# A feature-interaction tower: first block gathered by chunks, one joined table, no GpSimd low parts in the first section

## The chip, the cores and the metric

The kernel runs on one core of a Trainium2 chip. Its engines are TensorE (PE in the profile, with PEld for its weight loads), VectorE (DVE), ScalarE (ACT), GpSimd (POOL) and SyncE (SP, which here only issues DMAs). The metric is the device time of one execution in microseconds, as the median of several runs.

## The reference

2048 samples have 39 id features each. Every id picks a row of 16 numbers from the table of its field; the rows form `e` (sample, field, dimension). Three interaction layers follow, each with 128 outputs, then a small dense network:

```python
e = stack([tbl_0[ids[:, 0]], ..., tbl_38[ids[:, 38]]], axis=1)      # (2048, 39, 16)
x0 = xk = e
for W, b in ((w0, b0), (w1, b1), (w2, b2)):                         # W: (39, fields of xk, 128)
    z = relu(einsum('bhd,bkd,hks->bsd', x0, xk, W) + b[None, :, None])
    # layers 0 and 1: the first 64 outputs go on as xk, the other 64 to the result; layer 2: all to the result
h = concatenate([sum of the results over d, dense_ctx], axis=1)     # (2048, 256 + 16)
y = relu(relu(h @ W_top1 + b_top1) @ W_top2 + b_top2) @ W_top3
```

All is fp32.

## The kernel before

**Work.** A block is 128 samples, a chunk 32 samples by 16 dimensions, 512 columns. There are 64 chunks, four to a block. For each chunk a layer is one sum of matmuls over tiles: a tile holds, on 128 partitions, the products of a row of x0 with a row of xk (VectorE, line 498), and its weights are 128 x 128. Layer 0 uses symmetry and has 7 tiles, layers 1 and 2 have 20 each. A tile of layers 1 and 2 takes an x0 row repeated over 64 partitions, which is loaded so from DRAM (`x0_rep`, a ring of 32 tiles); layer 0 takes shifted rows (`shifts`, `own_sb`, `own_last_sb`).

**Kinds of groups.** Tiles go in groups, mostly of two (`GROUPS`). A WHOLE group is multiplied in fp32. A SHARED group is split: ScalarE casts the products to a high part (line 587), GpSimd subtracts it to get a low part (line 385), and TensorE does three faster matmuls a tile (high by high weights, high by low, low by high). An OWN group is split too, with the low part by VectorE. `ORDER` lists the steps of a phase for TensorE.

**Sections.** A phase is one layer of one chunk, written (layer, chunk). The FIRST section has the phases (0,0), (1,0), (0,1), (2,0), (1,1). LOOP runs seven times over eight chunks, with the phases (0,c), (2,c-1), (1,c) of each. LAST has what is left. The top network runs once per eight chunks.

**Embedding.** GpSimd gathers one field of a block at a time (`gather`, line 377), 39 gathers into one of two halves of `emb`. TensorE transposes (`turn`, line 633), ScalarE copies to `x0_sb` (`take_turned`, line 519), SP stores two copies to `x0_dram` (`store_x0`, line 283), and from there all loads of the four chunks come (`load_layer0`, `load_x0`, lines 295 to 321). Columns are ordered half, sample, eighth of the dimensions. All loads are in SP's one queue, in the order of the program; a wait there holds all that follow. Block 0 is gathered ahead of everything; block 1's gathers stand between the low parts of the FIRST section; in the LOOP, `GATHERS_AFTER` says how many gathers of the block after next follow which low part.

**Weights.** Layer 0's weights are the sum of two arrays. The split weights are made once by VectorE (lines 426 to 438) from `raw`, which lies in `x0_rep`. TensorE's matmuls wait for `weights_ready`, and so do the first loads of `x0_rep`.

## Time and profile before

| | |
|---|---|
| median of 3 runs | 2584.62 us (2581.77 to 2587.87) |
| the profiled execution's own time | 2576.55 us |
| its span in the profile | 2574.7 us |
| granted TensorE clock, mean | 0.989 |

The rows come from the profiled execution. The span runs from the first instruction to the last. Times in rows are microseconds from its start; "mean ns" and the like are said where they occur. The clock is given as a share of full speed (2.4 GHz; half is 1.2 GHz).

### The profile page before, as it was taken

How to read it: one execution, taken by the hardware profiler on the slowest of the kernel's cores; microseconds unless marked ns; L12 is line 12 of the kernel's file. 1: busy time of each engine (PE TensorE's matmuls, PEld its weight loads, DVE VectorE, ACT ScalarE, POOL GpSimd, SP SyncE). 2: the span in 40 equal slices, each digit the busy share in tenths (PEclk: the TensorE clock that was granted, in tenths of full speed). 3: DMA queues.
4: the chain of work that ended last, by engine and by line, in shares of the span. 5: the costliest groups of instructions: out<-in, count | busy, mean ns of one | idle time of the engine just before them, and what ended most of it. 6: DMA issues, size and time to landing. Idle time of an engine off the chain costs nothing.

```text
span 2574.7 us, 31595 instructions
## 1 busy us (share of the span) xinstructions
PE 2421.8 (94%) x7776; PEld 1453.2 (56%) x7776; DVE 2075.6 (81%) x1991; ACT 1224.0 (48%) x1433; POOL 1962.4 (76%) x1204
## 2 busy tenths in 40 slices
PE   0689999999999999999999999999999999999998
PEld 0346656555565555555655565555565556566664
DVE  1568888789877898789887888878888788878984
ACT  0335454445545455455554545544544445445552
POOL 6588888688877788688886888868888688866553
PEclk9889999999999999999999999999999999999999
DMA  2988999689896999789896899978999699888980
GB/s 84 225 199 208 215 224 221 151 211 218 210 210 166 216 227 215 163 226 224 213 218 164 216 216 223 209 163 208 218 209 226 147 225 215 210 190 204 226 195 6
DMA packets 293115, 509.62 MB, mean 198 GB/s; under 512 B 34312, under 2 KB 54544, under 8 KB 292640
## 3 DMA queue, kind: packets, MB, share of 16 engines
q1 hardware_dynamic: 272912, 501.99, 81.5%
q0 software_dynamic: 19968, 5.15, 1.8%
q8 instruction: 82, 1.34, 0.2%
q14 instruction: 137, 1.12, 0.2%
q10 hardware_dynamic: 16, 0.01, 0.0%
HBM read 496.79 MB, written 10.23 MB: 197 GB/s over the span
## 4 chain that ended last, share of the span: by engine, by line
POOL 35%; PE 28%; issue 19%; DMA 7%; SPq 6%; DVE 3%; ACT 1%; POOLq 0%; DVEq 0%; ACTq 0%
POOL prod_lo L385 21%; PE acc L679 15%; POOL emb L377 13%; DMA ids_sb<-ids 5%; PE acc L703 4%; PE acc L687 4%; PE acc L689 4%; DVE prod L498 2%; SPq L318 2%; DMA x_rep<-x_dram 1%; SPq L315 1%; SPq L305 1%; SPq L301 1%; DMA x_dram<-h 1%; ACT prod_hi L587 1%
## 5 line engine op out<-in xcount | busy, mean ns | idle before, releaser
L385 POOL TENSOR_TENSOR prod_lo<-prod,prod_hi 128x1024 fp32r<-128x1024 f32 x576 | 1364.5, 2383 | 424.7 <-ACT prod_hi L587 420.2
L498 DVE TENSOR_TENSOR prod<-x,x_rep 128x1024 f32<-128x1024 f32 x1152 | 1337.2, 1217 | 261.7 <-PE acc L689 131.0
L679 PE MATMUL acc<-prod,w_whole 128*128 128x512 f32 x2944 | 1404.1, 597 | 0.3
L587 ACT CAST prod_hi<-prod 128x1024 fp32r<-128x1024 f32 x576 | 603.7, 1048 | 565.5 <-DVE prod L498 386.4
L679 PEld LDWEIGHTS acc<-prod,w_whole 128*128 128x128 f32 x2944 | 559.3, 190 | 415.0 <-issue 343.4
L377 POOL DMA_INDIRECT emb<-tbl,ids_sb x624 | 597.6, 958 | 158.7 <-issue 126.9
L703 PE MATMUL acc<-prod_lo,w_hi 128*128 128x512 f32 x1344 | 656.5, 558 | 49.9 <-POOL prod_lo L385 49.7
L687 PE MATMUL acc<-prod_hi,w_hi 128*128 128x512 f32 x1344 | 606.1, 451 | 38.6 <-ACT prod_hi L587 38.5
L689 PE MATMUL acc<-prod_hi,w_lo 128*128 128x512 f32 x1344 | 533.6, 397 | 0.0
L703 PEld LDWEIGHTS acc<-prod_lo,w_hi 128*128 128x128 f32 x1344 | 252.2, 191 | 315.5 <-issue 215.4
L687 PEld LDWEIGHTS acc<-prod_hi,w_hi 128*128 128x128 f32 x1344 | 254.0, 189 | 151.7 <-issue 64.5
L689 PEld LDWEIGHTS acc<-prod_hi,w_lo 128*128 128x128 f32 x1344 | 254.9, 190 | 92.2 <-issue 40.7
L587 ACT CAST prod_hi<-own_prod 128x1024 fp32r<-128x1024 f32 x192 | 194.9, 1015 | 196.2 <-DVE own_prod L498 104.0
L498 DVE TENSOR_TENSOR own_prod<-x,x_rep 128x1024 f32<-128x1024 f32 x128 | 156.9, 1226 | 76.7 <-DMA x_rep<-x_dram 71.2
L498 DVE TENSOR_TENSOR prod<-x,shifts 128x1024 f32<-128x1024 f32 (+1 forms) x192 | 194.4, 1040 | 4.3 <-issue 1.7
L541 ACT ACTIVATE x<-acc,bias_sb 64x512 f32<-64x512 f32 x128 | 83.1, 649 | 199.6 <-PE acc L679 197.7
L546 ACT ACTIVATE direct<-acc,bias_sb 64x512 f32<-64x512 f32 (+1 forms) x192 | 131.3, 684 | 47.7 <-PE acc L679 44.3
L445 DVE TENSOR_TENSOR prod_lo<-own_prod,prod_hi 128x512 fp32r<-128x512 f32 x192 | 132.1, 688 | 24.2 <-ACT prod_hi L587 21.0
L498 DVE TENSOR_TENSOR own_prod<-spare,shifts 128x1024 f32<-128x1024 f32 x64 | 78.3, 1223 | 89.5 <-DMA shifts<-x_dram 53.4
L448 DVE TENSOR_TENSOR prod_hi<-own_prod,prod_hi 64x512 fp32r<-64x512 f32 (+1 forms) x192 | 132.6, 690 | 2.6
L524 ACT COPY x<-own_sb 128x512 f32<-128x512 f32 x64 | 37.7, 590 | 169.5 <-DVE prod L498 165.2
L542 ACT ACTIVATE x<-acc,bias_sb 64x512 f32<-64x512 f32 x128 | 83.5, 653 | 1.6
(33 smaller groups left out, 564.5 us busy)
## 6 DMA issues: line engine op xcount, KB each, us to landing
x_rep<-x_dram SPq DMA_DIRECT2D x576, 512.0 KB, 14.6
shifts<-x_dram SPq DMA_DIRECT2D x384, 256.0 KB
x_rep<-x_dram SPq DMA_DIRECT2D x64, 384.0 KB
own_last_sb<-x_dram SPq DMA_DIRECT2D x64, 256.0 KB
shifts<-x_dram SPq DMA_DIRECT2D x256, 64.0 KB
own_sb<-x_dram SPq DMA_DIRECT2D x64, 256.0 KB
emb<-tbl,ids_sb POOLq DMA_INDIRECT x624
x_dram<-h SPq DMA_DIRECT2D x32, 312.0 KB
```

The source lines that it names most:

```text
L377: pool.indirect_dma_start(out=emb[:, r, f * DIM:(f + 1) * DIM], out_offset=None, in_=tables[f], in_offset=bass.IndirectOffsetOnAxis(ap=ids ...
L385: nc.gpsimd.tensor_tensor(prod_lo[:, p:p + 2, :], prod[:, p:p + 2, :], prod_hi[:, hi:hi + 2, :].bitcast(f32), ALU.subtract).then_inc(pool_ ...
L445: nc.vector.tensor_tensor(prod_lo[:, p, :], own_prod[:, 0, :], prod_hi[:, hi, :].bitcast(f32), ALU.subtract)
L448: nc.vector.tensor_tensor(prod_hi[at, hi + 1, :], own_prod[at, 1, :], prod_hi[at, hi + 1, :].bitcast(f32), ALU.subtract).then_inc(vector_l ...
L498: nc.vector.tensor_tensor(to, x.unsqueeze(1).to_broadcast([128, n, COLS]), operand, ALU.mult).then_inc(prod_ready, 1)
L542: nc.scalar.activation(x[KEPT:128, :], z[kept, :], ACT.Relu, bias=b[kept, :]).then_inc(ready, 1)
L546: nc.scalar.activation(direct[at, p.chunk % 2, layer // 2, :], z[at, :], ACT.Relu, bias=b[at, :]).then_inc(phase_taken, 1)
L587: nc.scalar.copy(prod_hi[:, hi:hi + 2, :], src).then_inc(hi_ready, 1)
L679: last = nc.tensor.matmul(z, w_whole[:, k, :], prod[:, ring + i, :], start=first and i == 0, stop=final and i == len(g.tiles) - 1)
L687: nc.tensor.matmul(z, w_hi[:, k, :], prod_hi[:, hi + i, :], start=first and i == 0, stop=False)
L689: last = nc.tensor.matmul(z, w_lo[:, k, :], prod_hi[:, hi + i, :], start=False, stop=False)
L703: last = nc.tensor.matmul(z, w_hi[0:rows, k, :], moving, start=False, stop=final and i == len(g.tiles) - 1)
```

## The change

Host side: the 39 tables come as one `table`, with the first row of each field in `row0`; GpSimd adds `row0` to the ids with an integer addition (`find_rows`) before it gathers. The weights of SHARED groups come as `w12_plain`.

Block 0: ids come in by four DMAs as [32 samples x 4 groups of fields, chunk, 10], so that one gather of 128 rows fetches four fields of one chunk of 32 samples. Ten gathers make a chunk (the fortieth field is a zero row number), forty the block. Chunk 0 is transposed, copied and stored at once; chunks 1 to 3 are transposed inside phase (1,0) and stored from there. The store of a chunk is three DMAs in pieces of 32 columns, 128 bytes. VectorE prepares the weights after the ten gathers of chunk 0.

FIRST section: SHARED groups become PLAIN, that is fp32 matmuls with unsplit weights, with no cast and no low part. Block 1's gathers follow block 0's with nothing between.

Everywhere: columns are ordered dimension, sample; `x0_dram` has 64 rows a chunk instead of 78 (the second copy holds 24 fields); one gather of the LOOP moves from behind (0,1) to behind (1,6).

```diff
-GATHERS_AFTER = {(0, 1): 4, (2, 6): 2, (1, 0): 1, (1, 2): 1, (1, 4): 1, (1, 6): 1}
+GATHERS_AFTER = {(0, 1): 3, (2, 6): 2, (1, 0): 1, (1, 2): 1, (1, 4): 1, (1, 6): 2}
+FIRST_GATHERS, FIRST_WIDTH = 10, 10 * DIM
...
-FIRST = Section([(0, 0), (1, 0)] + steps_of([1]))
+FIRST = Section([(0, 0), (1, 0)] + steps_of([1]), plain=True)
+FIRST_TURNS, FIRST_TURNS_AT = {0: 1, 3: 2, 6: 3}, {0: 1, 5: 2, 9: 3}
...
         @block.sync
+            sp.dma_start(first_row0_sb[:], first_row0).then_inc(first_ids_loaded, 16)
+            for f in range(4):
+                none = f == 0
+                sp.dma_start(first_ids[32 * f:32 * (f + 1), :, none:],
+                             ids[0:ROWS, FIRST_GATHERS * f - 1 + none:FIRST_GATHERS * (f + 1) - 1]
+                             .rearrange("(c b) i -> b c i", c=PER_BLOCK)).then_inc(first_ids_loaded, 16)
...
+            def store_first_x0(c):
+                if c < PER_BLOCK - 1:
+                    sp.wait_ge(first_turned_taken, c + 1)
+                    signal = first_stored[c]
+                else:
+                    sp.wait_ge(turned_taken, TURNS)
+                    signal = x0_stored
+                sp.sem_inc(waited, 1)
+                halves = first_x0_sb.rearrange("p c f g b -> p c (f g) b")
+                base = x0_dram[c:c + 1, 0:1, :]
+                for row, p, half, n in ((0, 0, 0, 8), (FIELDS + HALF_GATHERS, 0, 1, 4), (FIELDS + 1, DIM, 0, 1)):
+                    rows = HALF_GATHERS * DIM - p
+                    to = bass.AP(base.tensor, base.offset + row * COLS,
+                                 [[SAMPLES, rows], [HALF_GATHERS * COLS, n], [1, SAMPLES]])
+                    sp.dma_start(to, halves[p:, c, half:half + n, :]).then_inc(signal, 16)
             def load_layer0(section, j, rel):
-                if rel % PER_BLOCK == 0:
+                if section is FIRST:
+                    sp.wait_ge(first_stored[rel], 16 * FIRST_STORES)
+                    sp.sem_inc(waited, 1)
+                elif rel % PER_BLOCK == 0:
...
-            store_x0(0)
+            store_first_x0(0)
             load_layer0(FIRST, None, 0)
             sp.wait_ge(weights_ready, 1)
             for k in range(5):
                 load_x0(FIRST, None, 0, k, None)
+            store_first_x0(1)
             load_layer0(FIRST, None, 1)
             for k in range(3):
                 load_x0(FIRST, None, 1, k, None)
+            store_first_x0(2)
+            store_first_x0(3)
...
         @block.gpsimd
+            def find_rows(r, n):
+                nc.gpsimd.tensor_tensor(ids_sb[:, r, :], ids_sb[:, r, :], row0_sb[:], ALU.add).then_inc(rows_ready, 1)
+                pool.wait_ge(rows_ready, n)
+                pool.sem_inc(pool_waited, 1)
-            for f in range(FIELDS):
-                gather(f, 0)
+            pool.wait_ge(first_ids_loaded, 16 * 5)
+            nc.gpsimd.tensor_tensor(first_ids[:], first_ids[:],
+                                    first_row0_sb[:].unsqueeze(1).to_broadcast([ROWS, PER_BLOCK, FIRST_GATHERS]),
+                                    ALU.add).then_inc(rows_ready, 1)
+            pool.wait_ge(rows_ready, 1)
+            for c in range(PER_BLOCK):
+                for i in range(FIRST_GATHERS):
+                    at = c * FIRST_WIDTH + i * DIM
+                    gather_rows(emb[:, 0, at:at + DIM], first_ids[:, c, i:i + 1],
+                                first_gathered[c] if c < PER_BLOCK - 1 else gathered[0])
             pool.wait_ge(ids_loaded[1], 16)
-            lows = [g for g in FIRST.groups if g.kind == SHARED]
-            for k, g in enumerate(lows):
-                low_part(FIRST, g, Counts(FIRST, None))
-                for f in range(FIELDS * k // len(lows), FIELDS * (k + 1) // len(lows)):
-                    gather(f, 1)
+            find_rows(1, 2)
+            for f in range(FIELDS):
+                gather(f, 1)
...
         @block.vector
             dve.wait_ge(weights_loaded, 16 * N_WEIGHTS)
+            dve.wait_ge(first_gathered[0], FIRST_ROWS)
...
             def reduce_chunk(section, j, rel):
-                    direct[:, rel % 2, :, :].rearrange("p w (h b q) -> p w b h q", h=2, q=DIM // 2),
-                    AX.XY, ALU.add).then_inc(reduced, 1)
+                    direct[:, rel % 2, :, :].rearrange("p w (d b) -> p w b d", d=DIM),
+                    AX.X, ALU.add).then_inc(reduced, 1)
...
         @block.scalar
+            nc.scalar.activation(h2[:, 0, 0:1], bias_sb[:, 0:1], ACT.Relu)
+            take_first_turned(0)
...
+                        if section is FIRST and p.n == 1 and g.i in FIRST_TURNS:
+                            take_first_turned(FIRST_TURNS[g.i])
...
         @block.tensor
+            def turn_first(c):
+                pe.wait_ge(first_gathered[c] if c < PER_BLOCK - 1 else gathered[0], FIRST_ROWS)
+                if c > 0:
+                    pe.wait_ge(first_turned_taken, c)
+                for g in range(2):
+                    at = c * FIRST_WIDTH + g * HALF_GATHERS * DIM
+                    last = nc.tensor.transpose(first_turned[:, g * ROWS:(g + 1) * ROWS],
+                                               emb[:, 0, at:at + HALF_GATHERS * DIM], eye_sb[:])
...
+                        if section is FIRST and p.n == 1 and n in FIRST_TURNS_AT:
+                            turn_first(FIRST_TURNS_AT[n])
+                        if g.kind == PLAIN:
+                            pe.wait_ge(prod_ready, before.groups + g.n + 1)
+                            i = 0 if part == "high" else 1
+                            k = PLAIN_LIST.index((p.layer, g.tiles[i]))
+                            last = nc.tensor.matmul(z, w_plain[:, k, :], prod[:, ring + i, :], start=first, stop=False)
```

## Rows read from the trace of the kernel before

**Rows 1.** The page: busy time per engine; the chain's shares by engine.

```profile
PE 2421.8 (94%) x7776; PEld 1453.2 (56%) x7776; DVE 2075.6 (81%) x1991; ACT 1224.0 (48%) x1433; POOL 1962.4 (76%) x1204
...
POOL 35%; PE 28%; issue 19%; DMA 7%; SPq 6%; DVE 3%; ACT 1%; POOLq 0%; DVEq 0%; ACTq 0%
```

**Rows 2.** Windows: length, busy us of PE, PEld, DVE, ACT, POOL; clock, DMA.

```profile
88.00:165.00 77.00, 57.81 (x151) 32.65 (x152) 50.73 (x49) 26.88 (x31) 63.30 (x48) 0.83 1.00 214
...
200.00:450.00 250.00, 248.40 (x806) 150.29 (x805) 218.64 (x211) 128.08 (x149) 209.30 (x129) 1.00 0.91 217
```

**Rows 3.** Timeline of ScalarE: start, us; outputs taken as phases (0,1), (2,0), (1,1), (2,1), (1,2) end.

```profile
123.70 0.65 ACT L541 ACTIVATE x<-acc,bias_sb 64x512 f32<-64x512 f32 x1
...
148.48 0.69 ACT L546 ACTIVATE direct<-acc,bias_sb 128x512 f32<-128x512 f32 x1 [3.44 <-PE acc L679]
172.17 0.65 ACT L541 ACTIVATE x<-acc,bias_sb 64x512 f32<-64x512 f32 x1 [9.34 <-PE acc L679]
...
193.29 0.68 ACT L546 ACTIVATE direct<-acc,bias_sb 128x512 f32<-128x512 f32 x1
208.53 0.65 ACT L541 ACTIVATE x<-acc,bias_sb 64x512 f32<-64x512 f32 x1 [4.66 <-PE acc L679]
```

**Rows 4.** Waits of TensorE from 165 us on: total, times, longest.

```profile
PE acc L703 <- POOL prod_lo L385: 36.4, 24, 3.9
```

**Rows 5.** The chain that ended last, in order of time: start, us, what.

```profile
0.76 1.75 DMA ids_sb<-ids
...
3.45 1.09 POOL emb L377
...
54.95 2.46 DMA emb<-tbl,ids_sb
57.55 1.06 PE spare L633 x4
...
59.98 1.99 ACT h L519 x2
...
111.64 3.41 PE acc L679 x4
...
116.00 1.72 PE acc L679 x4
```

**Rows 6.** Timeline of SP: start, us until all are issued.

```profile
62.07 0.83 SPq L283 DMA_DIRECT2D x_dram<-h  x2
66.25 0.66 SPq L295 DMA_DIRECT2D own_last_sb<-x_dram  x1
...
74.33 0.64 SPq L315 DMA_DIRECT2D x_rep<-x_dram  x1
```

**Rows 7.** Timeline of VectorE: preparation's first and last; waits for x0_rep.

```profile
13.79 0.56 DVE L426 TENSOR_TENSOR w_whole<-x_rep 128x384 f32<-128x384 f32 x1 [13.79 <-DMA w_whole<-w_whole]
...
20.59 0.42 DVE L438 CAST w_hi<-w_lo 32x128 fp32r<-32x128 f32 x1
...
103.81 1.23 DVE L498 TENSOR_TENSOR own_prod<-x,x_rep 128x1024 f32<-128x1024 f32 x1 [4.04 <-DMA x_rep<-x_dram]
...
153.28 1.23 DVE L498 TENSOR_TENSOR own_prod<-x,x_rep 128x1024 f32<-128x1024 f32 x1 [3.36 <-DMA x_rep<-x_dram]
```

**Rows 8.** Timeline of GpSimd: two gathers at the start; a block's begin in LOOP.

```profile
14.83 2.04 POOL L377 DMA_INDIRECT emb<-tbl,ids_sb  x1 [0.31 <-issue]
17.17 3.79 POOL L377 DMA_INDIRECT emb<-tbl,ids_sb  x1 [0.30 <-issue]
...
626.07 0.96 POOL L377 DMA_INDIRECT emb<-tbl,ids_sb  x1 [2.88 <-DMA ids_sb<-ids]
...
630.79 4.71 POOL L385 TENSOR_TENSOR prod_lo<-prod,prod_hi 128x1024 fp32r<-128x1024 f32 x2
```

**Rows 9.** Timeline of TensorE: its first matmul; two split matmuls in a row.

```profile
76.84 0.77 PE L687 MATMUL acc<-prod_hi,w_hi 128*128 128x512 f32 x1 [17.38 <-ACT prod_hi L587]
...
95.60 0.40 PE L687 MATMUL acc<-prod_hi,w_hi 128*128 128x512 f32 x1
95.83 0.40 PE L689 MATMUL acc<-prod_hi,w_lo 128*128 128x512 f32 x1
```

More of the change, by code:

```diff
@@ L26 @@
 CONTEXT, TOP1, TOP2 = 16, 512, 256
-WHOLE, SHARED, OWN = "whole", "shared", "own"
+WHOLE, SHARED, OWN, PLAIN = "whole", "shared", "own", "plain"
 SHIFTS_0, LAST_0, SHORT_0 = 5, 5, 6
@@ L34 @@
 RING_X = 32
+AGAIN = 24
+X0_ROWS = 1 + FIELDS + AGAIN
 GROUPS = {
@@ L83, with __init__ @@
 class Section:
-    def __init__(self, phases):
+    def __init__(self, phases, plain=False):
         self.phases = []
@@ L104, in __init__ @@
         self.splits, self.shared, self.own, self.steps = s, shared, own, at
-        self.split_groups = [g for g in self.groups if g.kind != WHOLE]
+        self.split_groups = [g for g in self.groups if g.split]
     def find(self, layer, chunk):
@@ L672, in section_matmuls @@
                         first, final = n == 0, n == len(p.order) - 1
-                        ring, hi = 2 * p_slot(section, g), 2 * hi_slot(section, g) if g.kind != WHOLE else None
+                        ring, hi = 2 * p_slot(section, g), 2 * hi_slot(section, g) if g.split else None
                         short = p.layer == 0 and g.kind == OWN
-                        if part == "whole":
+                        if section is FIRST and p.n == 1 and n in FIRST_TURNS_AT:
[5 more added lines that the diff above has]
+                            last = nc.tensor.matmul(z, w_plain[:, k, :], prod[:, ring + i, :], start=first, stop=False)
+                        elif part == "whole":
                             pe.wait_ge(prod_ready, before.groups + g.n + 1)
@@ L752, in pair_indices @@
         put(row, SHORT_0, 32 + row % 8, 16 + row % 32 // 8)
-    order = WHOLES[0] + SPLIT[0]
-    return one[:, order], other[:, order]
+    return one[:, TILES_0], other[:, TILES_0]
 def tile_weights(w, t):
@@ L767 @@
     one, other = pair_indices()
+    starts = np.cumsum([0] + [len(a[f"tbl_{f}"]) for f in range(FIELDS - 1)]).astype(np.int32)
     flat0 = np.concatenate([a["L0_rec_w0"].reshape(FIELDS * FIELDS, SIZE), np.zeros((1, SIZE), np.float32)])
@@ L776 @@
         "ids": a["ids"],
-        **{f"tbl_{f}": a[f"tbl_{f}"] for f in range(FIELDS)},
+        "table": np.concatenate([a[f"tbl_{f}"] for f in range(FIELDS)]),
+        "row0": np.broadcast_to(starts, (ROWS, FIELDS)),
+        "first_row0": np.repeat(np.append(starts[:1], starts).reshape(4, FIRST_GATHERS), SAMPLES, axis=0),
         "w0": flat0[one],
@@ L800 @@
     out = nc.dram_tensor("y", (BATCH, 1), mybir.dt.float32, kind="ExternalOutput").ap()
-    tables = [aps.pop(f"tbl_{f}") for f in range(FIELDS)]
-    build(nc, aps.pop("ids"), tables, **aps, out=out)
+    build(nc, **aps, out=out)
     result = run_bass_kernel_spmd(nc, [arrays], core_ids=[0])
```

186 lines of the change are left out of this document (118 added, 68 removed).

## The prediction, made before the change was run

> **What bounds the kernel now.** I read the busy shares first, then the chain of work that ended last, then windows, and last the first 175 us of each queue. By busy share this is a TensorE kernel, while the chain gives GpSimd the larger share [rows 1]. The windows settle it: from 200 us on TensorE is busy 248 of 250 us, and before 165 us it is not, while the DMA engines are full [rows 2]. So there are two stages. From about 172 us on, TensorE sets the time: one chunk takes 208.53 - 172.17 = 36.4 us, read from the end of one layer-1 phase to the next [rows 3]. There only its few waits can be shortened, of which those on GpSimd's low parts come to 36.4 us over all the rest of the span [rows 4]. Before that the start sets it, and a microsecond saved there is saved for good, if the loop goes on at its own pace.
>
> The start has three parts. First GpSimd issues 39 gathers of block 0 (the first at 3.45, the last at 54.95; less the 3.95 us that two of them took longer [rows 8], 38 steps of 1.25 us), and TensorE, ScalarE and the store follow one behind the other: the first load of chunk 0 goes out at 66.25 us [rows 5, 6]. Then the loads: VectorE waits for the last tiles of chunk 0 until 103.81 and for those of chunk 1 until 153.28 [rows 7]. Third, GpSimd puts 39 gathers of block 1 between the low parts of the phases (1,0), (2,0), (1,1), so that TensorE ends (2,0) at 148.5 and (1,1) at 172.2: 24 us for a phase of layer 1, which takes 208.53 - 193.29 = 15.2 in the loop [rows 3].
>
> **First part: the first load.** Five small id loads replace one. One of them lands 1.75 us after its issue [rows 5], and issues follow one another by 0.42 us, as the two stores' [rows 6], so the fifth lands near 0.76 + 4 x 0.42 + 1.75 = 4.2. Before, the first gather began 0.94 us after the landing. Ahead of it there is now an integer addition of 40 elements with its semaphore. The trace has none; it lies between nothing and the 2.36 us of a 1024-element low part [rows 8], and I take 0.7, since it has one twenty-fifth of the elements and a hand-over. So the first gather begins at 4.2 + 0.9 + 0.7 = 5.9, rounded up. Ten gathers instead of 39: the last begins at 5.9 + 9 x 1.25 = 17.2, lands 2.46 later [rows 5] at 19.7. Two transposes instead of the first four (1.06 us) are 0.6, and the copy of 256 columns is half of the 1.0 us copies, 0.5 [rows 5]; the table load ahead of them moves to a small activation while ScalarE has nothing else to do. The store starts at 20.9. From the first store issue to the first load it took 66.25 - 62.07 = 4.2 us [rows 6]; three stores carry a fifth of the bytes in pieces of 128 bytes, and I take 4.2 again, between 3 and 12 (three times). The first load goes at 25.1: **41 us earlier**.
>
> Weight preparation now waits for the first ten gathers. It took 13.79 to 21.0 [rows 7], 7.2 us, so it ends near 27; TensorE first needs it at 76.84 - 41 = 36 and SP for the first whole-row load at 74.33 - 41 = 33 [rows 6, 9]. It is hidden by 6 us; without this cover it would cost what is over.
>
> Two gathers of before took 2.04 and 3.79 us, not 0.94, and just these ran beside the preparation, whose start is when the weights had landed [rows 7, 8]. The ten gathers that now matter end before the preparation starts, so I charge them nothing; if the slowing came from the loads, they could lose the same 3.95 us, and the sum would be 37 us earlier instead of 41. The Trainium skill (GPSIMD Engine Reference, Specifications) says that GpSimd shares its SBUF interface with VectorE and suffers from VectorE instructions with two SBUF inputs; by that rule, the preparation slows the gathers of chunk 1 instead, and the trace agrees with it: gathers beside the loop's products, which read one operand from PSUM, take 0.96 us [rows 8].
>
> **Second part: the loads of the first section.** A chunk is 9 tiles of 128 x 512 for layer 0 (own_last, own, seven shifts) and 20 for x0_rep. Chunk 0's 29 took 66.25 to 103.81, 1.30 us each with the start from an empty queue; the 38 up to 153.28 (9 and 20 of chunk 1, 9 of chunk 2) took 49.5, 1.30 each too [rows 6, 7]. Since some of the first was start-up (about 3 us, 1.19 without it), I take 1.25, between 1.15 and 1.30. Chunk 0 is complete at 103.8 - 41 = 62.8. The gathers of chunks 1 to 3 end near 5.9 + 40 x 1.25 + 4 = 60 and are under TensorE's phase (1,0).
>
> New waits appear in SP's queue: the store of chunk 1 is issued behind chunk 0's loads, and SP then waits for its landing before it issues any load of chunk 1; behind that wait stand all of chunk 1's loads. The same comes again ahead of chunk 2's layer-0 loads. Each time the queue runs dry: the store, its landing, and the time to the next bytes, which I put at 4 us, the store-to-load time of [rows 6]. (Least 0, if the store overtakes nothing but lands with the loads' tail; most 8.) The last tiles of chunk 1 thus land at 62.8 + 38 x 1.25 + 2 x 4 = 118.3, against 153.28.
>
> **Third part: no low parts by GpSimd.** In the first section 28 tiles (two per layer-0 phase, eight per other phase, two and three phases) go as one fp32 matmul pair. Four such matmuls (two tiles) take 1.72 us at full and 3.41 at half clock [rows 5]; so a tile is 0.86 against three split matmuls at 0.23 [rows 9], 0.70. That is 0.16 x 28 = 4.5 us more for TensorE, up to 9 at half clock. ScalarE's casts and GpSimd's 2.4 us each go away. A phase of 15.2 us becomes 16.5.
>
> TensorE's own pace: first matmul at 36, (0,0) to 46 (seven tiles and their waits at half clock, an estimate), (1,0) to about 74 (tiles land until 62.8), (0,1) from 75 (its loads go out at 64, first matmul 10.6 us later as in [rows 6, 9]) to 83, (2,0) to 101, (1,1) to 117 at best. The loads are later: from the landing at 118.3 there follow the product (1.23 [rows 7]) and a cast of the length of the copies (1.0), 2.2 us, and five fp32 tiles and five split matmuls, 5 x 0.86 + 5 x 0.23 = 5.5 us at full clock and 11 at half; with some of the clock lost in the wait, 8.5. So (1,1) ends at 126.8 instead of 172.2: **45 us earlier**.
>
> **Loop.** Per block GpSimd gets the addition (0.7) and one gather fewer behind the (0,1) low part (1.25), moved behind (1,6), where GpSimd otherwise waits for ScalarE. Where SP's ids come late, GpSimd waits 2.88 us and then issues four gathers before TensorE gets its next low part [rows 8]. So the change takes up to 0.5 us from 14 such places, 7 us; TensorE waits at about half of them, and I take **2 us**. Bounds: 1.05 x 14 = 15 saved if the addition is 0.2 us, 1.15 x 14 = 16 lost if it is 2.4 us. The sums' reduction, 1024 elements like a product (1.23 [rows 7]) and once a chunk, reads other strides; VectorE is busy 219 of 250 us [rows 2], so 31 us in seven chunks cover it, 4.5 a chunk, more than a doubling would take: nothing. The turned copy and the smaller second store of the loop are off TensorE's path: nothing.
>
> **Sum.** 45 + 2 = 47 us. The profiled execution took 2576.55 us (its span 2574.7 and 1.9 around it), so 2529.5. The median of the runs shown is 8.1 above it, so in the measure of the runs I expect 2537.
>
> **Rivals.**
> 1. TensorE, not the loads, ends the first section: the queue doesn't run dry, because SP has the stores out in time and tiles come at 1.15 us. Then (1,1) ends at 117, 55 earlier, and with a loop gain of 5 the time is 2584.6 - 60 = 2525. For it: the DMA engines were full without a gap from 88 to 153 us. Against it: SP's waits stand in order. Chance 0.14.
> 2. The small stores are slow. If each of the three on the path takes 8 us more (12 instead of 4), 24 us are given back: 2561; with one or two of them, 2545 to 2553. For it: each chunk is 1024 pieces where a block was 624. The Trainium skill (DMA: Bandwidth & Descriptors, Specifications) asks for 512 bytes a piece for full rate; at that a store of 0.13 MB would cost as 0.52 MB, less than the 0.64 MB of before, which still gives my 4.2 us. Chance 0.16.
> 3. Slower: the integer addition on GpSimd. It stands in the loop between ids and gathers 14 times, and each microsecond over 1.25 delays a low part. It undoes 45 us from 45 / 14 + 1.25 = 4.5 us on; at 6 us, 14 x 4.75 = 67 are lost and the time is 2606. For it: it is a form the trace doesn't show. Against: a 1024-element subtraction takes 2.36. Chance 0.04.
> 4. The gain is given back, as the loop's first chunks now start with no tiles loaded ahead: the DMA engines are busy for 0.91 of the loop [rows 2], so 30 us of lead take some ten chunks to win back. If TensorE waits for them, most of 47 us is lost: within 5 us of before. Against: chunk 2's rows need be there only 20 us into its phases. Chance 0.03.
>
> The forecast has 0.63. From 2521 (rival 1 and a little more) to 2554 (most of rival 2) no more than 2 in 10 is left out. A measurement of this kernel can tell about 0.2%, 5 us. Faster 0.93, same 0.03, slower 0.04.
>
> **What would show it.** In the profile after: the first load of chunk 0 near 25 us; ten gathers before the first transpose; weight preparation between 20 and 28; SP waiting for the stores twice with DMA idle some 4 us; VectorE's last wait for chunk 1's tiles near 118; the end of (1,1) near 127; then a chunk of 36.4 us and fewer waits on GpSimd. I am wrong if the addition takes over 2 us, if a store takes over 8, or if the loop's chunk changes.

## The result and the profile after

The changed kernel takes 2547.1 us (median, 2541.9 to 2550.7) where the kernel before, timed beside it, takes 2586.2: the ratio is 0.984, with a 95% interval from 0.982 to 0.986. Timed a second time, it gave 2546.7 and 0.984 (0.981 to 0.986). The forecast was 2537, with a range from 2521 to 2554. So some 42 us were gained by the ratio (39 between the two medians) where 47 were forecast. The profiled executions stand 28 us apart (2576.55 and 2548.28), since that of before was quicker than every timed run of it; a second profile of the changed kernel took 2541.59, so two traces of one kernel differ by some 7 us.

The page after, busy time and shares of the chain, beside [rows 1]:

```profile
PE 2432.9 (96%) x7748; PEld 1445.1 (57%) x7748; DVE 2124.7 (83%) x1994; ACT 1192.2 (47%) x1422; POOL 1932.9 (76%) x1208
...
PE 40%; POOL 24%; issue 16%; DMA 7%; SPq 7%; DVE 4%; ACT 1%; POOLq 0%; DVEq 0%; ACTq 0%
```

ScalarE and GpSimd do less, as meant. VectorE does 49 us more, which the forecast took to be covered.

**The start.** The landing of chunk 0's last gather, from the chain that ended last, and SP's timeline, beside [rows 5, 6]:

```profile
17.09 5.46 DMA emb<-table,first_ids
```
```profile
23.81 1.62 SPq L348 DMA_DIRECT2D x_dram<-h  x3
27.26 0.62 SPq L363 DMA_DIRECT2D own_last_sb<-x_dram  x1
...
49.20 9.09 SPq L348 DMA_DIRECT2D x_dram<-h  x3
65.76 0.58 SPq L363 DMA_DIRECT2D own_last_sb<-x_dram  x1
...
79.87 13.89 SPq L348 DMA_DIRECT2D x_dram<-h  x6
95.21 0.59 SPq L363 DMA_DIRECT2D own_last_sb<-x_dram  x1
```

The first load goes out at 27.26 instead of 66.25. Then SP's queue shows the two places that the forecast named: a store is issued behind the loads, and the next load follows 16.6 and 15.3 us after the store's first issue. GpSimd and VectorE, beside [rows 7, 8]:

```profile
4.49 0.26 POOL L476 TENSOR_TENSOR first_ids<-first_ids,first_row_sb 128x40 int32<-128x40 int32 x1 [3.65 <-DMA first_ids<-ids]
5.71 1.10 POOL L450 DMA_INDIRECT emb<-table,first_ids  x1 [0.95 <-POOL first_ids L476]
...
23.33 2.06 POOL L450 DMA_INDIRECT emb<-table,first_ids  x1 [0.30 <-issue]
...
26.95 2.21 POOL L450 DMA_INDIRECT emb<-table,first_ids  x1 [0.30 <-issue]
```
```profile
22.65 0.56 DVE L523 TENSOR_TENSOR w_whole<-x_rep 128x384 f32<-128x384 f32 x1 [22.65 <-DMA emb<-table,first_ids]
...
29.71 0.21 DVE L539 CAST w_hi<-w_lo 32x128 fp32r<-32x128 f32 x1
...
64.84 1.23 DVE L599 TENSOR_TENSOR own_prod<-x,x_rep 128x1024 f32<-128x1024 f32 x1 [3.46 <-DMA x_rep<-x_dram]
...
118.61 1.23 DVE L599 TENSOR_TENSOR own_prod<-x,x_rep 128x1024 f32<-128x1024 f32 x1 [3.44 <-DMA x_rep<-x_dram]
```

The integer addition takes 0.26 us, and the first gather follows 0.95 us behind it. Two gathers take over 2 us, as before, and they moved with the weight preparation, from 14.8 and 17.2 to 23.3 and 27.0. The last tiles of chunk 0 are there at 64.84, forecast 62.8, and those of chunk 1 at 118.61, forecast 118.3, before 153.28.

TensorE's first matmul, and the ends of phases on ScalarE, beside [rows 3, 9]:

```profile
37.88 0.76 PE L821 MATMUL acc<-prod_hi,w_hi 128*128 128x512 f32 x1 [14.57 <-ACT prod_hi L697]
```
```profile
83.12 0.65 ACT L651 ACTIVATE x<-acc,bias_sb 64x512 f32<-64x512 f32 x1 [5.03 <-PE acc L813]
...
99.71 0.69 ACT L656 ACTIVATE direct<-acc,bias_sb 128x512 f32<-128x512 f32 x1 [8.60 <-issue]
...
128.79 0.65 ACT L651 ACTIVATE x<-acc,bias_sb 64x512 f32<-64x512 f32 x1
...
155.41 0.69 ACT L656 ACTIVATE direct<-acc,bias_sb 128x512 f32<-128x512 f32 x1 [1.34 <-PE acc L813]
```

These are the ends of (0,1), (2,0), (1,1) and (2,1). Against before they are 40.6, 48.8, 43.4 and 37.9 us earlier. So the first section gains 43.4, and 5.5 of that are gone two phases later. From there the difference of the two traces falls further, to 34.3 at the end of the loop and 28.2 at the end of the span. Some of the gain is given back, and the experiments look for where. TensorE's waits on GpSimd, as in [rows 4] from 165 us on:

```profile
PE acc L837 <- POOL prod_lo L467: 36.6, 28, 2.5
```

They come to as much as before; the loop's waits did not shrink.

### The profile page after: what moved, and what is told of

It reads as the page before. It is cut to its first block, busy times and chain, and to the rows that moved or that the text cites. A ratio compares the mean times of both kernels' runs of the same rounds, so it can differ in the third digit from the quotient of the medians.

```text
span 2546.5 us, 31591 instructions
## 1 busy us (share of the span) xinstructions
PE 2432.9 (96%) x7748; PEld 1445.1 (57%) x7748; DVE 2124.7 (83%) x1994; ACT 1192.2 (47%) x1422; POOL 1932.9 (76%) x1208
## 4 chain that ended last, share of the span: by engine, by line
PE 40%; POOL 24%; issue 16%; DMA 7%; SPq 7%; DVE 4%; ACT 1%; POOLq 0%; DVEq 0%; ACTq 0%
PE acc L813 21%; POOL prod_lo L467 15%; POOL emb L450 9%; PE acc L837 6%; PE acc L823 5%; PE acc L821 5%; DVE prod L599 3%; DMA ids_sb<-ids 3%; DMA x_dram<-h 2%; DMA x_rep<-x_dram 2%; SPq L386 2%; SPq L383 1%; SPq L373 1%; SPq L369 1%; ACT prod_hi L697 1%
## 5 line engine op out<-in xcount | busy, mean ns | idle before, releaser
L467 POOL TENSOR_TENSOR prod_lo<-prod,prod_hi 128x1024 fp32r<-128x1024 f32 x562 | 1331.6, 2384 | 416.0 <-ACT prod_hi L697 409.6
L697 ACT CAST prod_hi<-prod 128x1024 fp32r<-128x1024 f32 x562 | 589.1, 1048 | 559.6 <-DVE prod L599 423.5
L837 PE MATMUL acc<-prod_lo,w_hi 128*128 128x512 f32 x1316 | 637.8, 554 | 40.5 <-POOL prod_lo L467 40.2
L450 POOL DMA_INDIRECT emb<-table,ids_sb x585 | 556.8, 952 | 137.9 <-issue 117.3
L821 PE MATMUL acc<-prod_hi,w_hi 128*128 128x512 f32 x1316 | 591.1, 449 | 30.0 <-ACT prod_hi L697 29.2
L823 PE MATMUL acc<-prod_hi,w_lo 128*128 128x512 f32 x1316 | 521.7, 396 | 0.0
L837 PEld LDWEIGHTS acc<-prod_lo,w_hi 128*128 128x128 f32 x1316 | 244.9, 189 | 298.5 <-issue 211.6
L823 PEld LDWEIGHTS acc<-prod_hi,w_lo 128*128 128x128 f32 x1316 | 248.8, 189 | 86.9 <-issue 36.3
L656 ACT ACTIVATE direct<-acc,bias_sb 64x512 f32<-64x512 f32 (+1 forms) x192 | 131.3, 684 | 48.6 <-PE acc L813 36.6
L560 DVE TENSOR_REDUCE sums<-direct 128x64 f32<-128x1024 f32 x64 | 127.5, 1991 | 7.3 <-ACT direct L656 7.3
L651 ACT ACTIVATE x<-acc,bias_sb 64x512 f32<-64x512 f32 x128 | 83.1, 649 | 100.4 <-PE acc L813 98.1
```

The costliest lines, as they stand in the source:

```text
L450: pool.indirect_dma_start(out=to, out_offset=None, in_=table, in_offset=bass.IndirectOffsetOnAxis(ap=rows.bitcast(u32), axis=0),).then_inc ...
L467: nc.gpsimd.tensor_tensor(prod_lo[:, p:p + 2, :], prod[:, p:p + 2, :], prod_hi[:, hi:hi + 2, :].bitcast(f32), ALU.subtract).then_inc(pool_ ...
L560: nc.vector.tensor_reduce(sums[:, :, at:at + SAMPLES], direct[:, rel % 2, :, :].rearrange("p w (d b) -> p w b d", d=DIM), AX.X, ALU.add).t ...
L656: nc.scalar.activation(direct[at, p.chunk % 2, layer // 2, :], z[at, :], ACT.Relu, bias=b[at, :]).then_inc(phase_taken, 1)
L697: nc.scalar.copy(prod_hi[:, hi:hi + 2, :], src).then_inc(hi_ready, 1)
L821: nc.tensor.matmul(z, w_hi[:, k, :], prod_hi[:, hi + i, :], start=first and i == 0, stop=False)
```

## The experiments

Two experiments undo one half of the start each, one makes SP's queue flow on, and the others look for what the loop gives back. Ratios are to the kernel before, each with its 95% interval.

**The low parts put back on GpSimd.** The first section without `plain=True`, its 14 low parts between the gathers:

```diff
-FIRST = Section([(0, 0), (1, 0)] + steps_of([1]), plain=True)
+FIRST = Section([(0, 0), (1, 0)] + steps_of([1]))
```

> The chunked first block stays, but SHARED groups of the first section are split again and GpSimd makes their 14 low parts, with the 69 gathers left between them. If both halves of the change are worth something: GpSimd then has 79 gathers at 1.25 us and 14 low parts at 2.4 us to do from 5.7 us on, 132 us without waits, so phase (1,1) ends near 140 to 150 us instead of 128.8, and the time is 12 to 20 us above the changed kernel (2547), 2559 to 2567. If the loads alone set the first section, GpSimd is hidden and the time is within 3 us of 2547.

Measured: 2554.9 us, 0.988 (0.986 to 0.990): less than the 2559 to 2567 expected, but not hidden either. (1,1) ended at 153.14 by the start of its last output, later than the 140 to 150 expected and 23.0 later than in the changed kernel (130.14), but the end of the span was only 6.6 later. So 16.4 of the 23.0 us come back behind (1,1). Some 5 of them are in phase (2,1), which takes 13.9 us here and 18.6 in the changed kernel; the rest is spread over the loop, and part of it may be no more than the 7 us by which two traces differ.

**Block 0 gathered whole.** 39 gathers, four transposes a turn and one store as before; the unsplit weights stay.

```diff
-            store_first_x0(0)
+            store_x0(0)
```

> The first section keeps the unsplit matmuls, but block 0 is gathered whole as before: 39 gathers, one store, and no store between the loads. If the chunked start is the larger half: first load near 67 us, (1,1) ends near 160 us, about 31 us above the changed kernel, near 2578. If the missing low parts were the larger half of the gain, it stays near 2556 or below.

Measured: 2581.7 us, 0.997 (0.995 to 0.999). (1,1) ended at 166.66, 36.5 later, and the span 31.6 later. Undoing either half costs 23.0 or 36.5 at (1,1), together 59.5, where both together are worth 43.4. So at the end of (1,1) the halves need one another: with the whole block first, unsplit weights are worth 43.4 - 36.5 = 7 us; with GpSimd's low parts kept, the chunks are worth 43.4 - 23.0 = 20. The timed runs don't show this: there, undoing the halves costs 0.004 and 0.013, some 10 and 34 us, together about what the whole change gains, since the loop gives back most of what the unsplit weights bring.

**Stores from ScalarE's queue.** Chunks 1 to 3 are stored by ScalarE as soon as it has copied them.

```diff
                             take_first_turned(c)
+                            act.wait_ge(first_turned_taken, c + 1)
+                            issue_first_store(act, c, first_stored[c])
```

> The changed kernel, but the stores of chunks 1 to 3 are issued by ScalarE behind its own copies instead of by SP behind the loads, so that SP need not wait for them. If the dry queue costs about 4 us at each of two places or more, the last tiles of chunk 1 come 8 to 15 us earlier, (1,1) ends between 114 and 121 instead of 128.8, and the time is 2533 to 2540. If the bytes of the loads alone set the first section, the gain is below 3 us.

Measured: 2547.8 us, 0.983 (0.981 to 0.985): no gain to be seen, and (1,1) ended only 0.7 us earlier (129.44 for 130.14). Windows of both, first the changed kernel, then this one (length, busy us of the engines, clock, DMA share, GB/s):

```profile
90.00:96.00 6.00, 6.00 (x16) 2.83 (x15) 5.96 (x8) 1.01 (x1) 4.60 (x5) 1.00 0.73 126
96.00:102.00 6.00, 6.00 (x16) 2.86 (x16) 4.59 (x5) 0.69 (x1) 4.48 (x6) 1.00 0.65 170
102.00:118.00 16.00, 10.05 (x21) 3.73 (x19) 1.22 (x1) 0.00 (x0) 4.12 (x5) 0.87 1.01 246
```
```profile
90.00:96.00 6.00, 6.00 (x17) 2.97 (x16) 6.00 (x6) 0.00 (x0) 4.47 (x6) 1.00 1.08 232
96.00:102.00 6.00, 6.00 (x16) 2.72 (x15) 1.78 (x2) 0.69 (x1) 4.47 (x6) 1.00 1.07 211
102.00:118.00 16.00, 8.36 (x17) 2.97 (x15) 1.31 (x2) 0.00 (x0) 4.57 (x5) 0.76 1.07 221
```

The dry spot at 90 to 102 us, where the share was 0.73 and 0.65, is gone. Yet the last tiles of chunk 1 came at 117.92 instead of 118.61: behind the dry spot the changed kernel moved 246 GB/s, and this one 221. The bytes were not lost: from 0 to 118.6 us this kernel moved 213 GB/s and the changed one 203, some 1.2 MB less. The same loads stand ahead of these tiles in both, so what was gained is loads that stand behind them. In slices of 2.1 us, the changed kernel moved 268 and 323 GB/s from 102 to 106 and 223 to 236 after that, and this kernel 169 to 210 from 100 to 108; why stays open. The first dry spot stayed, as SP still waited 15.5 us for the store of chunk 1, issued at 47.34 from the other queue: it landed only when the loads ahead of it were through.

**The reduction by rows.** The sums read 16 neighbouring columns instead of 16 that are 128 bytes apart. These belong to several samples, so the sums are not the reference's.

```diff
-                    direct[:, rel % 2, :, :].rearrange("p w (d b) -> p w b d", d=DIM),
+                    direct[:, rel % 2, :, :].rearrange("p w (b d) -> p w b d", d=DIM),
```

> The changed kernel, but the reduction over the dimensions reads 16 neighbouring columns instead of every 32nd (it sums other numbers than the reference does; the work is the same). If the strided read is what took the reduction from 1.21 to 1.99 us, it goes back to 1.21. If those 0.78 us delay the low parts at the begin of each block, the time falls by 3 to 10 us to 2537 to 2544. If VectorE has the slack that the prediction gave it, the time stays at 2547 within 2 us.

Measured: 2526.2 us, 0.975 (0.973 to 0.978).

**The reduction by rows with the right sums, in two ways.** ScalarE puts the columns in order as it takes a phase's output: it either writes with a step or reads with one. This is the first; the second has `p b d` for `p d b` on both sides, and both have the reduction's edit from above.

```diff
-                nc.scalar.activation(direct[at, p.chunk % 2, layer // 2, :], z[at, :], ACT.Relu,
+                nc.scalar.activation(direct[at, p.chunk % 2, layer // 2, :].rearrange("p (b d) -> p d b", d=DIM),
+                                     z[at, :].rearrange("p (d b) -> p d b", d=DIM), ACT.Relu,
```

> The changed kernel with the order put right where it costs least: ScalarE, which writes the 512 activations of a phase into direct, writes them by sample (it reads 32 neighbouring columns and writes each 64 bytes apart), and VectorE's reduction then reads 16 neighbouring columns. Nothing is left out. Theory A (the 2.0 us reduction was the loss, and VectorE's time is on the path): the reduction takes 1.21 us again, and the time is that of the run with the reduction by rows, some 20 us under the changed kernel: 2527, ratio 0.976. Rival B (ScalarE pays what VectorE saves): the three activations a chunk into direct get longer; if each doubles, from 0.68 to 1.4 us, that is 2.1 us a chunk in front of casts that TensorE waits for, and half the gain or all of it goes: 2537 to 2550, ratio 0.980 to 0.985.

> The same as the run with ScalarE writing by sample, but with the stride on the other side: ScalarE reads the accumulator in PSUM with a stride of 32 columns (128 bytes) and writes 512 neighbouring columns. Nothing is left out. Theory A: reduction 1.21 us, time near 2527, as there; the side of the stride makes no difference to ScalarE. Rival B: a strided read costs ScalarE what it cost VectorE (0.76 ns a column and partition, so 0.68 becomes 1.07 us): 1.2 us a chunk on ScalarE, and 2530 to 2540.

Measured: 2526.7 us, 0.974 (0.972 to 0.976) with the writes; 2525.5 us, 0.973 (0.970 to 0.976) with the reads. Groups by form (count, busy us, mean ns) of the changed kernel, of the writes and of the reads:

```profile
L560 DVE TENSOR_REDUCE sums<-direct 128x64 f32<-128x1024 f32 x64 | 127.5, 1991 | 7.3 <-ACT direct L656 7.3
```
```profile
L656 ACT ACTIVATE direct<-acc,bias_sb 64x512 f32<-64x512 f32 x128 | 147.6, 1153 | 3.2
L560 DVE TENSOR_REDUCE sums<-direct 128x64 f32<-128x1024 f32 x64 | 77.3, 1208 | 9.1 <-ACT direct L656 9.1
```
```profile
L656 ACT ACTIVATE direct<-acc,bias_sb 64x512 f32<-64x512 f32 x128 | 87.5, 683 | 3.2
L560 DVE TENSOR_REDUCE sums<-direct 128x64 f32<-128x1024 f32 x64 | 77.3, 1208 | 8.7 <-ACT direct L656 8.7
```

The reduction of before took 1209 ns. With the change it takes 1991, 0.78 us more, 64 times: 50 us of VectorE, the 49 that its busy time rose by. Reading by rows it takes 1208 again. ScalarE's activations take 1153 ns when they write with a step, and 683, as without one, when they read PSUM with a step. The 0.47 us more on ScalarE cost no time that the runs can tell; the 0.78 us on VectorE cost 0.984 - 0.973 to 0.984 - 0.975 of 2590, 23 to 28 us in the three runs, each good to some 9 us. That is about half of the 50. What VectorE waited for from 210 us on (us in total, times, longest), in the changed kernel and with the reads:

```profile
DVE own_prod L599 <- DMA x_rep<-x_dram: 89.4, 35, 4.6
...
DVE prod L599 <- PE acc L823: 36.6, 25, 3.8
```
```profile
DVE prod L599 <- PE acc L824: 88.3, 37, 4.3
...
DVE own_prod L599 <- DMA x_rep<-x_dram: 65.5, 29, 4.5
```

Read the lines on PE: the time for which VectorE waits for TensorE to free a buffer, that is, in which it is ahead, is 88.3 us with the reads and 36.6 in the changed kernel. In the run with only the reduction by rows it is 78.1. The waits for tiles tell less: they are 65.5 here, but 89.7 in that run, as many as in the changed kernel. The same place in both, the end of phase (1,8) of the third turn, on VectorE's timeline, again the changed kernel first:

```profile
995.73 1.23 DVE L599 TENSOR_TENSOR own_prod<-x,x_rep 128x1024 f32<-128x1024 f32 x1 [2.82 <-DMA x_rep<-x_dram]
996.87 2.03 DVE L560 TENSOR_REDUCE sums<-direct 128x64 f32<-128x1024 f32 x1
...
1008.10 2.35 DVE L599 TENSOR_TENSOR prod<-x,x_rep 128x1024 f32<-128x1024 f32 x2
```
```profile
988.58 1.21 DVE L560 TENSOR_REDUCE sums<-direct 128x64 f32<-128x1024 f32 x1
...
1002.14 2.36 DVE L599 TENSOR_TENSOR prod<-x,x_rep 128x1024 f32<-128x1024 f32 x2 [3.13 <-PE acc L824]
```

With the short reduction VectorE has 3.13 us in hand when the next phase of layer 2 begins; with the long one and a late tile it has none, and the tile's 2.82 us are the larger part of that. In the program, SP issues loads by VectorE's progress, so a VectorE that is late gets its next tiles late too. That the reduction costs time is shown by the three runs; that it does so along this way is read from the waits and not tried by itself.

**The kernel before, moved in its program.** In the trace of after, the last phase of each turn of the loop is some 2 us shorter than before. That phase holds the jump back to the loop's start.

```diff
             act.wait_ge(consts_loaded, 16 * N_CONSTS)
+            for _ in range(64):
+                act.sem_inc(act_steps, 1)
             take_turned(0)
```

> The kernel before, with 64 semaphore increments that nobody waits for put at the start of ScalarE's program, where it waits for the first gathers: nothing in its work or order changes, only where its loop stands in the program. In the profile before, ScalarE's first cast after each of the six jumps back to the loop's start comes 4.4 to 4.8 us after the copy ahead of the jump, with two packets of the instruction queue in between; in the kernel after, 2.5 to 2.8 us with one. Theory A (the place of ScalarE's loop in its program, and so how many pieces of code must be loaded one after the other behind the jump, is what made the loop of the changed kernel 2 us shorter per turn, by accident): the gap here is 2.5 to 2.8 us as well, and the time falls by 6 x 2 = 12 us: 2574, ratio 0.995. Rival B (it is the work around the end of the loop, such as the landing of the store of the results from another partition): the gap stays 4.4 to 4.8 us, ratio 1.000.

Measured: 2578.1 us, 0.994 (0.992 to 0.996). ScalarE at the first jump in the kernel before, in this one, and in the changed kernel:

```profile
466.60 0.58 ACT L524 COPY x<-own_sb 128x512 f32<-128x512 f32 x1
471.70 1.01 ACT L587 CAST prod_hi<-own_prod 128x1024 fp32r<-128x1024 f32 x1 [4.52 <-PE acc L679]
```
```profile
468.18 0.58 ACT L525 COPY x<-own_sb 128x512 f32<-128x512 f32 x1
471.21 1.01 ACT L588 CAST prod_hi<-own_prod 128x1024 fp32r<-128x1024 f32 x1 [2.45 <-DVE prod L499]
```
```profile
432.50 0.58 ACT L634 COPY x<-own_sb 128x512 f32<-128x512 f32 x1
435.55 1.01 ACT L697 CAST prod_hi<-own_prod 128x1024 fp32r<-128x1024 f32 x1 [2.47 <-DVE prod L599]
```

The gap falls from 4.5 to 2.5 us, and likewise at all six jumps (4.4 to 4.8 before; 2.4 to 2.7 here). Packets of the instruction queue between copy and cast (count, MB, share), before and here:

```profile
q14 instruction: 2, 0.02, 1.4%
```
```profile
q14 instruction: 1, 0.01, 0.9%
```

That 64 instructions which do no work make the kernel 10 to 22 us faster is shown; 12 of these are the six gaps. That the time goes into loading code, two pieces one after the other instead of one, is read from the packets, which begin some 2 us apart, and is not tried by itself. The Trainium skill (Runtime: NRT & Kernel Launch, Instruction fetch mechanics) says that a taken branch to code that isn't loaded makes the engine wait for a fetch, and the trace agrees. The changed kernel's program for ScalarE ahead of its loop is another, and so its loop stands elsewhere too. The 14 casts that it lacks there (562 for 576 in all) are not the reason alone: with them put back, in the run with the low parts on GpSimd, the gaps are 2.2 to 2.8 us as well.

**Ids two chunks earlier.**

```diff
-                if section is LOOP and rel % PER_BLOCK == 2:
-                    load_ids(2 * j + 2 + r, r, gathered_in(r, j + 1))
+                if section is LOOP and rel == 4:
+                    load_ids(2 * j + 3, 1, gathered_in(1, j + 1))
+                if section is LOOP and rel == 8:
+                    load_ids(2 * j + 4, 0, gathered_in(0, j + 2))
```

> The changed kernel with each load of ids in the loop issued two chunks earlier (those of block 2 at the very start, those of the other blocks while the loop is two chunks ahead of their use). Nothing is left out. Theory A (SP's queue lets the ids land 17 us after their issue, behind the tiles, GpSimd waits for them 8.9 us in all, and what follows on TensorE in phase (2,c) of the first chunk of a block is 1.5 to 2 us longer for it): GpSimd no longer waits for ids, the integer addition and the gathers follow the low part at once, and the loop is 5 to 9 us shorter: 2538 to 2542, ratio 0.981. Rival B (the integer addition with its semaphore, 1.06 us, and three gathers of 1.25 us in front of the next low part set this, and the ids are late by little): 0 to 4 us, 2543 to 2547, ratio 0.983 to 0.984.

Measured: 2541.4 us, 0.980 (0.978 to 0.982), 0.004 or some 9 us below the changed kernel, with intervals that overlap a little. GpSimd's wait, 8.9 us in the changed kernel,

```profile
POOL ids_sb L460 <- DMA ids_sb<-ids: 8.9, 7, 1.9
```

is gone. Late ids are not new with the change: in the kernel before the same wait is 17.3 us from 110 us on, in 7 places too. Most of the 5.5 us lost behind the first section is phase (2,1), which took 18.6 us in the changed kernel and 13.7 before. There the ids of block 2, issued at 114.55, were 18.2 us on their way behind tiles, and GpSimd waited 1.7 us for them. The phase takes 16.9 here; 14.7 when the reduction is short as well, and 13.7 when the addition and a gather are moved too (the last two kernels below).

**The addition left out; the changed kernel again.** These two and the two that follow ran side by side.

```diff
-                            find_rows(r, 2 * j + 3 + r)
```

> The changed kernel itself once more, as the mark for the three runs beside it: 2547, ratio 0.984 with an interval of 0.002 either way. What differs from the first measurement is what two measurements on two chips or days can differ by.

> The changed kernel without the integer addition in the loop: its 14 additions and their semaphores (1.06 us each) are left out, so that the rows gathered there are those of the wrong field; the number of gathers, their sizes and their order stay. Theory A (the prediction's: the addition delays a low part wherever ids come late, and TensorE waits at about half of the places): 14 x 1.06 = 14.8 us at the most, about 7 us faster than the changed kernel beside it, ratio near 0.981. Rival B (the addition is hidden, since the late ids or the gathers set the end there anyway): under 3 us, ratio as that of the changed kernel.

Measured: 2546.7 us, 0.984 (0.981 to 0.986) for the changed kernel; 2541.8, 0.982 (0.980 to 0.983) without the addition. 4.9 us lie between the medians, with intervals that overlap: that is between what the two theories say, and the runs don't decide it.

**Both repairs; then GpSimd's work moved too.** The second kernel also does the addition a block ahead and takes one gather of each chunk from (0,1) to (1,6):

```diff
-GATHERS_AFTER = {(0, 1): 3, (2, 6): 2, (1, 0): 1, (1, 2): 1, (1, 4): 1, (1, 6): 2}
+GATHERS_AFTER = {(0, 1): 2, (2, 6): 2, (1, 0): 1, (1, 2): 1, (1, 4): 1, (1, 6): 3}
```

> Two repairs of the changed kernel at once, nothing left out: ScalarE reads the accumulator by sample, so that the reduction reads neighbouring columns, and the ids of each block are loaded two chunks earlier. By themselves they gave ratios of 0.9726 and 0.9801 to the kernel before, against 0.984 for the changed kernel. Theory A (two separate losses: VectorE's longer reduction, GpSimd's late ids): the gains add up, 22 to 29 and 6 to 10 us, and the time is some 32 us below the changed kernel, ratio 0.970 to 0.972. Rival B (both act through the same wait of TensorE for low parts): no better than the better of the two, 0.973 to 0.975.

> As the run with both repairs, and GpSimd's work moved to where it waits for ScalarE: the integer addition for a block is done at the end of the block ahead of it, and one more gather of each chunk goes from behind the low part of layer 0 to behind the last low part of layer 1. Nothing is left out. Theory A (TensorE's remaining waits for low parts, 33 us, stand where additions and gathers are queued ahead of a low part): 1.06 us of addition at 14 places and 1.25 us of gather at 56 places leave the way, TensorE's waits for GpSimd fall from some 30 to under 20 us, and the time is 5 to 15 us below the run with both repairs, ratio 0.965 to 0.969. Rival B (those waits are paid by another limit, ScalarE's casts or VectorE's products, that comes next): within 4 us of the run with both repairs.

Measured: 2513.9 us, 0.971 (0.969 to 0.973), and 2507.8 us, 0.969 (0.967 to 0.971). So the two repairs add up as far as can be told (33 us below the changed kernel, where 32 were expected; the interval ends where the rival's range begins), and the last kernel beats both the kernel before, by 3.1%, and the changed one, by 1.5%. Whether the last step gave anything over the repairs the timed runs leave within their intervals (6 us); the spans, 2515.9 and 2502.6, say 13, but the first is that of the slowest of its five executions. TensorE's waits from 125 us on in the two, and VectorE's for tiles from 210 us on in the second:

```profile
PE acc L839 <- POOL prod_lo L468: 25.5, 23, 1.7
PE acc L823 <- ACT prod_hi L699: 9.0, 14, 3.8
```
```profile
PE acc L825 <- ACT prod_hi L701: 23.7, 37, 3.8
```
```profile
DVE own_prod L602 <- DMA x_rep<-x_dram: 135.2, 45, 3.9
```

In the second, no wait of TensorE for GpSimd is left in the list. Part of that comes back as waits for ScalarE's casts (9.0 to 23.7 us), and VectorE waits for tiles longer than in any other kernel here. So the loads are likely to be the next limit, which no run tries.

## Why the prediction was right and where it was wrong

**The first load: 27.3 instead of 25.1.** The order of events was right. The tenth gather was issued at 17.09, forecast 17.2, but took 5.46 us to land, where 2.46 from [rows 5] was taken: that row is from a time with the DMA engines busy for 0.08 of it, while here they were loading constants and weights (0.89 from 12 to 17 us, 0.41 from 17 to 23). That this is why was not tried by itself. The store's way to the first load, with its small pieces, was 3.45 us, forecast 4.2. So rival 2 fails on the store that decides the first load. The prediction named a store of over 8 us as a sign that it is wrong, and on the chain that ended last the stores of chunks 1 and 2 did take 10.66 and 9.79 us to land. They stand behind loads; that of chunk 0, in the same pieces and with no load ahead of it, took 2.41, so the loads are what they waited for. The Trainium skill (DMA: Bandwidth & Descriptors, Specifications) asks for pieces of 512 bytes for full rate; the estimate by that rule was 4.2 us as well, and the 3.45 do not contradict it.

**The integer addition: 0.26 us and 0.81 to 0.95 of hand-over,** where 0.7 was taken for both. In the loop it is 1.06 us in all, less than one gather. Rival 3 is out. Its price in the loop, with the gather that moved, is below.

**Weight preparation is hidden:** it ends at 29.9, SP's first whole-row load goes at 35.4 and the first matmul at 37.9. The slow gathers, 2.06 and 2.21 us, moved with it and are chunk 1's. The second ran beside VectorE's subtractions (25.79 to 29.21), the first mostly beside its casts (23.91 to 25.75), which have one input; another gather, from 25.70 to 26.64, ran inside a subtraction and took 0.94. The Trainium skill (GPSIMD Engine Reference, Specifications) says that GpSimd shares its SBUF interfaces with VectorE and contends with VectorE's instructions that have two SBUF inputs or run in a 2-port mode. The trace agrees that the slow gathers go with the preparation; that two inputs are what slows them, as the prediction had it, it does not show.

**The loads: 118.6 instead of 118.3, by a split that is not proved.** The two dry spots are there: the DMA share was 0.77, 0.54, 0.73 and 0.65 in the four windows of 6 us at 60 to 72 and 90 to 102, a loss of 0.23 + 0.46 + 0.27 + 0.35 = 1.31 windows or 7.9 us, and 8 were forecast. But with the second one taken away the tiles came only 0.7 us earlier. So the sum held, while "4 us for each" isn't the price of the wait. That the sum came within 0.3 us is luck besides: the first load was 2.2 us late, and the 53.8 us from chunk 0's last tiles to chunk 1's made good for it, where 55.5 were forecast. Rival 1, the queue that never runs dry, is not borne out, though no run took away the first dry spot.

**The first section: 43.4 us (47.3 in the second profile), forecast 45.** Right in size. The phases met the forecast within 2 us: (0,1) ended at 83 as forecast, (2,0) at 100 for 101, (1,1) at 128.8 for 126.8. Most of the last 2 us lie behind the last tiles: 10.2 us from them to the end of (1,1), forecast 8.5.

**The loop: here a step failed.** The step was: "The sums' reduction [...] reads other strides; VectorE is busy 219 of 250 us [rows 2], so 31 us in seven chunks cover it, 4.5 a chunk, more than a doubling would take: nothing." The bound on its length was good: it went up by 0.78 us, less than a doubling. The cover was not there. VectorE's idle time was read as free, but it was made, for the most part, of waits for TensorE's buffers and for tiles. Two of its lines in the kernel before, from 210 us on:

```profile
DVE prod L498 <- PE acc L689: 119.6, 43, 4.3
...
DVE own_prod L498 <- DMA x_rep<-x_dram: 63.8, 34, 3.6
```

Only the first kind, in which VectorE is ahead, is a reserve; a chunk whose tiles come late has little of it, as the two timelines above show, and SP's loads hang on VectorE's progress besides. The price was 23 to 28 us where nothing was forecast. The Trainium skill (Advanced Engine Details and Errata, SBUF Cachelines) has the rule that speaks against this edit: SBUF is read in lines of 16 bytes, and a new line for every element costs. The trace agrees: 16 neighbouring numbers 1.21 us, a step of 128 bytes 1.99 us.

**A gain that no step contains** stood against it: the jump back in ScalarE's program, 2 us at six places, 12 us by the rows and 10 to 22 by the runs. (From (1,1) to the last phase the traces of the kernel before and of the moved one differ by only 5.9 us, as the moved one is slower elsewhere; one trace of each can't tell more.)

**The addition and the moved gather: 2 us forecast.** With the reduction by rows and the loop's place alike, they are what is left. From the end of (1,1) to the end of the last phase the moved kernel before took 2375.6 us; the three kernels with reduction by rows took 2371.7, 2369.7 and 2376.9, on average 2.8 us less. With 7 us between these three, that can't be told from 2 or from nothing. Some 5 us are lost at the loop's start, so about 8 would be gained in the other chunks, which is worked out and not shown. "Fewer waits on GpSimd" was a miss: 36.6 us for 36.4. Rival 4, a loop that starts without tiles loaded ahead, named the right place and the wrong thing: from 132 to 175 us VectorE waited for no tile. By the runs with the ids early, late ids are 1.7 us of the 4.9 lost in (2,1), and the long reduction and GpSimd's addition and gathers the rest.

**The end.** Behind the last phase's output the profiles differ by a further 6 us. The windows of the top layers before and after (the seventh number is the granted clock):

```profile
2560.00:2571.00 11.00, 9.20 (x30) 6.06 (x29) 0.00 (x0) 1.67 (x5) 0.00 (x0) 0.84 0.00 0
```
```profile
2532.00:2543.00 11.00, 8.93 (x23) 5.89 (x22) 0.00 (x0) 1.94 (x5) 0.00 (x0) 0.60 0.00 0
```

TensorE ran the same matmuls at a lower granted clock behind its wait for the last reduction. The moved kernel before, whose last reduction is short, shows the same stretch (25.4 us from the last phase's output to the end, against 19.7 before and 26.0 after), so it comes without this change too. It may come oftener with it: all seven profiles with the long reduction, where TensorE waits 2.7 us for it, end so, and four of the seven with the short one, where it waits 2.0 to 2.5; two of the other three are the changed kernel with the reads and the last kernel (19.8 and 19.7).

**The sum.** A start worth 43 to 47 us, 10 to 22 from the place of the loop, about 3 from the rest of the loop, and 23 to 28 lost to the reduction: 28 to 49, and the runs say 42. The total came near its forecast by luck: an unseen gain made good about half of an unseen loss. The start, the term with the most working, was the one sized well.

## What to carry to other kernels

Before an engine's idle time is counted as cover, ask what each of its waits is for and who waits for its progress: a longer instruction ahead of late tiles can be paid for, here with about half of its 50 us, even where the engine is idle for an eighth of the stretch. When the order of columns changes, look at every reader of them, and put the step where it costs nothing, here in ScalarE's read of PSUM (683 ns with it, 683 and 684 without). And where a change alters the number of instructions ahead of a loop, compare the jump back before crediting the change with what the loop gains.

## What the hardware showed that was not expected

- A step of 128 bytes costs VectorE's reduction 65% (1.99 for 1.21 us, 1024 numbers a partition). A step of 64 bytes on ScalarE's writes to SBUF costs 69% (1.15 for 0.68 us, 512 numbers), and a step of 128 bytes on its reads of PSUM nothing (0.68).
- Jumping back in these loops leaves ScalarE idle for 2.2 to 2.9 us, or 4.4 to 4.8 in the kernel before, and 64 empty instructions ahead of that kernel's loop turn the one into the other.
- A small transfer at the end of a full queue is late by the queue: 19.5 KB of ids took 18.2 us from 114.55, and a store from another engine's queue landed no sooner than the loads ahead of it.
- In the 16 us behind a dry spot the loads moved 246 GB/s (323 in one slice of 2.1 us), and 221 in the same stretch of the run without that dry spot; one trace of each.
